# A two-layer gated cross-attention block in float32 by split products: attention steps of 256 tokens in a new written-out order, loads on two queues, and three PSUM banks for the second feed-forward's products

## What was changed

Norms, transposes, the query projection, rope and the outputs become stages of half a group (256 tokens), with a PSUM bank each, and four half-sized buffers hold normalised rows in place of two whole ones. `PLAN` is a written-out table of all stages in one order. Rope's last addition runs on VectorE for the first group. `small` (the identity matrix, biases and gates) gives its last columns to a later load, `late`, and goes out first on ScalarE's queue, with the context and `rope_k`. ScalarE does one small Exp at its start, and TensorE runs 50 products of zeroed tiles ahead of its first stage. In the second feed-forward `up` has three banks and the attention three. The cost in work is this: there are 32 norm stages where there were 18, and the matmuls of the model are the same.

```diff
-def feed_forward():                      # chunk by chunk: delta1 of the last, base1/up0, down two or three behind
-BESIDE = [...]                           # attention of the later groups at given places
+TURN_ON_DVE = (0,)
+WARM = 50
+ORDER = """
+stats.0.0.0 wq0 norm.0.0.0 stats.0.0.1 lnT.0.0.0 wkv0 norm.0.0.1 q.0.0 ctx_stats lnT.0.0.1 rope.0.0 piece.1 kv.0 q.0.1 rope.0.1 qT.0.0 kvT.0
...
+res0.0.1 norm.1.0.0 q.1.0 stats.1.0.1 lnT.1.0.0 norm.1.0.1 rope.1.0 q.1.1 bias.0.0 lnT.1.0.1 rope.1.1
+up0.0.0 qT.1.0 high0.0.0
+up0.0.1 qT.1.1 piece.5 lg.1.0 lg.1.1 stats.0.2.1 lg.1.2 exp.1.0 down.0.0.0 soft.1.0 exp.1.1 exp.1.2 soft.1.1 lg.1.3 stats.0.2.0 exp.1.3
...
+base1.1.0 down.1.0.5 norm.2.3.0
+base1.1.1 down.1.0.6 norm.2.3.1 lnT.3.2.1 delta1.1.0
+base1.1.2 delta1.1.1 down.1.0.7 lnT.2.3.0 lnT.2.3.1
...
+base1.3.5 down.1.3.0 delta1.3.3 down.1.3.1 delta1.3.4
+base1.3.6 down.1.3.2 delta1.3.5
+base1.3.7 delta1.3.6 down.1.3.3 delta1.3.7 down.1.3.4 down.1.3.5 down.1.3.6 down.1.3.7 resf.1.3
+"""
-SIDE_BANKS, ALL_BANKS = 4, 8
+ALL_BANKS, SIDE_BANKS, UP_BANKS = 8, {0: 4, 1: 3}, {0: (4, 5), 1: (3, 4, 5)}
...
-        xn = [sb(f"xn{n}", [P, TILES, D]) for n in range(2)]
+        xn = sb("xn", [P, 4, 2, D])
...
-            sp.dma_start(small[:, :], t_in["small"]).then_inc(in_small, 16)
+            act.dma_start(small[:, :], t_in["small"]).then_inc(in_small, 16)
+            act.dma_start(ctx_rows[:, :, :], t_in["ctx"]).then_inc(in_ctx, 16)
...
+            nc.scalar.activation(first_exp[:, :], minus_half[:, :], ACT.Exp)
...
-                    for c in range(DCH):
-                        act.wait_ge(side_full.sem, side_full.at("lnT", l, g, c))
-                        nc.scalar.activation(T_h[set_of_norm(l, g)][:, c, :], side_of("lnT", l, g, c)[:, :], ACT.Copy).then_inc(xT_hi.sem, 1)
+                    act.wait_ge(side_full.sem, side_full.at("lnT", *key))
+                    nc.scalar.activation(T_h[set_of_norm(l, g)][:, :, HALF[b]], side_of("lnT", *key)[:, :].rearrange("p (c t) -> p c t", c=DCH),
+                                         ACT.Copy).then_inc(xT_hi.sem, 1)
...
+                    if g in TURN_ON_DVE:
+                        dve.wait_ge(rot.sem, rot.at(g, h))
+                        v.tensor_tensor(turned[:, h, :], turned[:, h, :], wide[:, h, :], ALU.add).then_inc(turned_ok.sem, 1)
...
-                    held = back((l, g, c), 2)
+                    bank, held, side = up_of((l, g, c)), up_before((l, g, c)), SIDE_EARLY.get(UP_BANK[l, g, c])
                     if held:
                         sig = second if held[0] else act_ok
                         pe.wait_ge(sig.sem, sig.at(*held))
...
+            pe.wait_ge(memset_ok, POOL_MEMSETS)
+            for _ in range(WARM):
+                mm(banks[ALL_BANKS - 1][0:PAIR - CTX, 0:PAIR], kb_l[:, 0:CTX], kb_h[:, :], start=True, stop=True)
+            pe.wait_ge(in_small, 16)
```

More of the change, by code:

```diff
@@ L60, in set_of_norm @@
     return set_of(l // 2, g)
[L65 to L69, removed]
@@ L72, in attention1 @@
[L72 to L86, removed]
@@ L87 @@
-PIECES_FIRST = 4
-LAG = (2, 3)
-def feed_forward():
[L93 to L106, removed]
@@ L109, in at @@
[L109 to L134, removed]
@@ L136 @@
[L136 to L148, removed]
+TURN_ON_DVE = (0,)
+WARM = 50
+ORDER = """
+stats.0.0.0 wq0 norm.0.0.0 stats.0.0.1 lnT.0.0.0 wkv0 norm.0.0.1 q.0.0 ctx_stats lnT.0.0.1 rope.0.0 piece.1 kv.0 q.0.1 rope.0.1 qT.0.0 kvT.0
+stats.0.1.0 qT.0.1 gates piece.4 lg.0.0 exp.0.0 lg.0.1 norm.0.1.0 lg.0.2 exp.0.1 exp.0.2 soft.0.0 stats.0.1.1 soft.0.1 lg.0.3 soft.0.2 vo.0
@@ new lines @@
+up0.0.4 down.0.0.1 pT.1.3 stats.0.3.1 lnT.0.2.0 lnT.0.2.1 high0.0.3 piece.6 pv.1.1
+up0.0.5 q.2.0 res0.1.1 q.2.1 high0.0.4 stats.1.1.1 rope.2.0 down.0.0.2 down.0.0.3 norm.1.1.0 rope.2.1 vo.1 picks norm.1.1.1 qT.2.0 high0.0.5
+down.0.0.4
+up0.0.6 high0.0.6 qT.2.1 lnT.1.1.0 kp.0 lnT.1.1.1 high0.0.7
+up0.0.7 bias.1.0 lg.2.0 down.0.0.5 stats.0.3.0 exp.2.0
+up0.1.0 soft.2.0 lg.2.1 bias.0.1 high0.1.0 piece.16 exp.2.1
+up0.1.1
+up0.1.2 lg.2.2 down.0.0.6 lg.2.3 down.0.0.7 exp.2.2 resf.0.0 soft.2.1 exp.2.3 stats.2.0.1 lora_a soft.2.2 lora_b.0 down.0.1.0 norm.0.3.0
@@ new lines @@
+pT.2.0 pT.2.1 high0.1.1
+up0.1.3
+up0.1.4 vp.0 pv.2.0 soft.2.3 res0.2.0 pT.2.2 lnT.0.3.0 down.0.1.1 norm.0.3.1 high0.1.2 pT.2.3 q.3.0 stats.1.2.0 stats.2.0.0 norm.1.2.0
+pv.2.1 down.0.1.2 high0.1.3 lnT.0.3.1
+up0.1.5 high0.1.4 down.0.1.3 rope.3.0 high0.1.5 res0.2.1 stats.1.2.1 q.3.1 down.0.1.4 norm.1.2.1 rope.3.1 qT.3.0 bias.2.0 lora_b.1
+up0.1.6 lnT.1.2.0 lnT.1.2.1 high0.1.6 lg.3.0 qT.3.1
+up0.1.7 norm.2.0.0 high0.1.7 vp_low.0
+up0.2.0 exp.3.0 lg.3.1 down.0.1.5 lnT.2.0.0 down.0.1.6 norm.2.0.1 lg.3.2 resf.0.1 lg.3.3 bias.1.1 exp.3.1 exp.3.2 soft.3.0 high0.2.0
@@ new lines @@
+down.0.1.7 piece.8
+up0.2.1 lnT.2.0.1
+up0.2.2 high0.2.1
+up0.2.3 stats.2.1.0 down.0.2.0 soft.3.1 exp.3.3 soft.3.2 pT.3.0 qp.0 pT.3.1 bias.2.1 high0.2.2 high0.2.3 down.0.2.1 pv.3.0 sc.0 res0.3.0
+sc_low.0
+up0.2.4 down.0.2.2 soft.3.3 stats.1.3.0 pT.3.2 piece.9 out.0.0 high0.2.4 pT.3.3 res1.0.0 out.0.1 stats.3.0.0 pv.3.1 res1.0.1
+up0.2.5 norm.1.3.0 norm.2.1.0 norm.3.0.0 res0.3.1
+up0.2.6 high0.2.5 stats.3.0.1
+up0.2.7 stats.1.3.1 lnT.3.0.0 lnT.1.3.0 norm.3.0.1 norm.1.3.1 down.0.2.3 high0.2.6 down.0.2.4 lnT.3.0.1 piece.11 lnT.2.1.0 lnT.1.3.1
@@ new lines @@
+down.0.2.5 piece.10 stats.2.1.1 u.0 norm.2.1.1 high0.2.7
+up0.3.0 high0.3.0 resf.0.2 down.0.2.6 lnT.2.1.1
+up0.3.1 high0.3.1 down.0.2.7
+up0.3.2 piece.13 qp.1 down.0.3.0 stats.2.2.0 down.0.3.1 high0.3.2 sc.1 sc_low.1
+up0.3.3 down.0.3.2 bias.3.0 piece.14
+up0.3.4 high0.3.3 out.1.1 out.1.0 res1.1.1 high0.3.4 res1.1.0 stats.3.1.0 high0.3.5 stats.3.1.1
+up0.3.5 down.0.3.3 piece.15 norm.3.1.0 stats.2.2.1
+up0.3.6 high0.3.6 piece.12 down.0.3.4 kp.1 down.0.3.5 norm.3.1.1 lnT.3.1.0
+up0.3.7 norm.2.2.0 lnT.3.1.1 down.0.3.6 high0.3.7 lnT.2.2.0 bias.3.1
@@ new lines @@
+base1.0.0 norm.2.2.1
+base1.0.1 delta1.0.0 resf.0.3 u.1
+base1.0.2 down.0.3.7 lnT.2.2.1 down.1.0.0 delta1.0.1 qp.2 delta1.0.2
+base1.0.3 vp.1 sc.2 vp_low.1
+base1.0.4 sc_low.2 delta1.0.3 stats.2.3.0 down.1.0.1 out.2.0 out.2.1 res1.2.0
+base1.0.5 stats.3.2.0 down.1.0.2 res1.2.1 delta1.0.4 norm.3.2.0
+base1.0.6 delta1.0.5 down.1.0.3 stats.3.2.1 lnT.3.2.0
+base1.0.7 delta1.0.6 norm.3.2.1 down.1.0.4 delta1.0.7 stats.2.3.1
+base1.1.0 down.1.0.5 norm.2.3.0
+base1.1.1 down.1.0.6 norm.2.3.1 lnT.3.2.1 delta1.1.0
@@ new lines @@
+base1.1.2 delta1.1.1 down.1.0.7 lnT.2.3.0 lnT.2.3.1
+base1.1.3 delta1.1.2 u.2 resf.1.0 qp.3 delta1.1.3
+base1.1.4 down.1.1.0 sc.3
+base1.1.5 sc_low.3 down.1.1.1 delta1.1.4
+base1.1.6 out.3.1 out.3.0 res1.3.0 down.1.1.2 stats.3.3.0 res1.3.1 norm.3.3.0 delta1.1.5 down.1.1.3 delta1.1.6
+base1.1.7 stats.3.3.1 down.1.1.4 lnT.3.3.0
+base1.2.0 delta1.1.7
+base1.2.1 norm.3.3.1 down.1.1.5 delta1.2.0
+base1.2.2
+base1.2.3 down.1.1.6 delta1.2.1 down.1.1.7 resf.1.1
+base1.2.4 delta1.2.2 down.1.2.0 down.1.2.1 lnT.3.3.1
@@ new lines, with stage_of @@
+base1.2.5 delta1.2.3 u.3
+base1.2.6 delta1.2.4 delta1.2.5 down.1.2.2 down.1.2.3
+base1.2.7
+base1.3.0 delta1.2.6 delta1.2.7 down.1.2.4 down.1.2.5 delta1.3.0
+base1.3.1 down.1.2.6
+base1.3.2 resf.1.2 down.1.2.7 delta1.3.1
+base1.3.3 delta1.3.2
+base1.3.4
+base1.3.5 down.1.3.0 delta1.3.3 down.1.3.1 delta1.3.4
+base1.3.6 down.1.3.2 delta1.3.5
+base1.3.7 delta1.3.6 down.1.3.3 delta1.3.7 down.1.3.4 down.1.3.5 down.1.3.6 down.1.3.7 resf.1.3
+"""
+def stage_of(word):
+    kind, *key = word.split(".")
+    return (kind, *(int(k) for k in key))
@@ L149 @@
+PLAN = [stage_of(word) for word in ORDER.split()]
 assert len(PLAN) == len(set(PLAN))
-assert all(place < len(FF_SLOTS) for _, places in BESIDE for place in places)
 TILES_OF = {
-    "lnT": lambda l, g: [("lnT", l, g, c) for c in range(DCH)],
-    "q": lambda g: [("q", g, h) for h in range(2)],
-    "qT": lambda g: [("qT", g, p) for p in range(2)],
+    "lnT": lambda l, g, b: [("lnT", l, g, b)],
+    "q": lambda g, b: [("q", g, b)],
+    "qT": lambda g, b: [("qT", g, b)],
     "lg": lambda g, t: [("lg", g, t)],
@@ L159 @@
     "pT": lambda g, t: [("pT", g, t)],
-    "pv": lambda g, t: [] if t % 2 else [("pv", g, t // 2)],
+    "pv": lambda g, b: [("pv", g, b)],
     "qp": lambda g: [("qp", g, c) for c in range(DCH)],
     "sc": lambda g: [("sc", g)],
-    "out": lambda g: [("out", g, b) for b in range(2)],
+    "out": lambda g, b: [("out", g, b)],
     "u": lambda g: [("u", g)],
@@ L172 @@
 }
-SIDE_BANKS, ALL_BANKS = 4, 8
+ALL_BANKS, SIDE_BANKS, UP_BANKS = 8, {0: 4, 1: 3}, {0: (4, 5), 1: (3, 4, 5)}
+ACC_BANK = 6
 def side_tiles():
-    bank, held, n = {}, {}, 0
-    first = PLAN.index(("up0", 0, 0))
-    before_of = {}
+    bank, held, before_of, early, n, last = {}, {}, {}, {}, 0, ALL_BANKS
+    first, second = PLAN.index(("up0", 0, 0)), PLAN.index(("base1", 0, 0))
     for k, s in enumerate(PLAN):
+        if k == first:
+            early = {b: held[b] for b in held if b >= SIDE_BANKS[0]}
+        if k == second:
```

(159 more changed lines are left out.)

151 lines of the change are left out of this document (59 added, 92 removed).

## The computation

```python
x = x + tanh(g_xattn[0]) * L0_xattn(layernorm(x), ctx, mask)      # rmsnorm, 4 heads of 64, rope, masked softmax
x = x + tanh(g_ffn[0])   * (gelu(layernorm(x) @ w1 + b1) @ w2 + b2)              # 256 -> 1024 -> 256
x = x + tanh(g_xattn[1]) * relu((relu(qp @ kp.T) / 16 + mask1) @ vp)             # qp, kp, vp: relu(x @ W + bias), no softmax
out = 0
for k in range(2):                                                               # two chosen experts of rank 16
    out += top_k_values[k] * (relu(h @ wi.T + (h @ A[k].T) @ B[k].T) @ wo.T)     # h = layernorm(x)
x = x + tanh(g_ffn[1]) * out
```

## Where the time went without the edit

| | |
|---|---|
| median of 3 executions | 387.96 us (386.51 to 389.46) |
| the profiled execution: its own time, its span | 387.12 us, 385.3 us |
| TensorE matmul (PE) | 326.4 us busy, 85% |
| VectorE (DVE), ScalarE (ACT), GpSimd (POOL) | 215.4 us (56%), 181.6 us (47%), 162.0 us (42%) |
| mean granted TensorE clock | 0.956 of full speed |
| chain that ended last, by engine | PE 55%, DVE 17%, ACT 13%, issue 8%, POOL 4%, DMA 1% |

### One profiled run, no edit

How to read it: one execution, slowest core, us unless ns; L and a number is a source line. 1 busy time by engine, 2 the same in 40 slices (tenths; PEclk the granted TensorE clock), 3 DMA queues, 4 the chain that set the end, 5 groups by cost and what they waited for, 6 DMA issues and landing times.

```text
span 385.3 us, 5493 instructions
## 1 busy us (share of the span) xinstructions
PE 326.4 (85%) x1984; PEld 284.3 (74%) x1984; DVE 215.4 (56%) x495; ACT 181.6 (47%) x414; POOL 162.0 (42%) x151
## 2 busy tenths in 40 slices
PE   0767784699997999788977999979989997999995
PEld 0655663688884898577966889868878777788885
DVE  2845461384767468433684648655677564644643
ACT  2436338634489315965345635453435424333331
POOL 2342245764636444246565666122422234233332
PEclk9989696899999999989996999998999999999999
DMA  7900020020000002000201100000001000100101
GB/s 245 371 24 3 0 54 2 27 68 3 0 3 0 2 2 87 0 2 27 56 1 54 29 0 2 0 1 2 0 2 54 3 0 0 56 0 3 54 2 54
DMA packets 8776, 12.46 MB, mean 32 GB/s; under 512 B 839, under 2 KB 5524, under 8 KB 8750
## 3 DMA queue, kind: packets, MB, share of 16 engines
q1 hardware_dynamic: 8750, 12.11, 9.9%
HBM read 10.01 MB, written 2.10 MB: 31 GB/s over the span
## 4 chain that ended last, share of the span: by engine, by line
PE 55%; DVE 17%; ACT 13%; issue 8%; POOL 4%; DMA 1%; DVEq 1%; POOLq 0%; SPq 0%; ACTq 0%
PE up L897 20%; PE side L897 16%; PE ffn_acc L897 15%; ACT probs L581 3%; DVE hid L877 2%; DVE hid L875 2%; DVE st L726 2%; POOL turned L516 2%; DVE T_l L754 2%; ACT r L666 2%; DVE x L856 1%; PE side L933 1%; DMA small<-in_small 1%; ACT xn L564 1%; PE side L1015 1%
## 5 line engine op out<-in xcount | busy, mean ns | idle before, releaser
L522 POOL TENSOR_TENSOR hid_l<-hid,hid_h 128x512 fp32r<-128x512 f32 x64 | 83.4, 1304 | 123.4 <-ACT hid_h L672 88.4
L672 ACT ACTIVATE hid_h<-hid 128x512 fp32r<-128x512 f32 x32 | 20.2, 632 | 73.3 <-DVE hid L877 73.3
L875 DVE TENSOR_SCALAR hid<-up,small 128x512 f32<-128x512 f32 x32 | 24.0, 749 | 31.5 <-PE up L897 31.4
L897 PE MATMUL up<-T_h,w_h 128*128 128x512 f32 x64 | 28.4, 444 | 10.2 <-ACT probs L581 5.2
L897 PE MATMUL ffn_acc<-wo_h,hid_h 128*128 128x256 f32 x128 | 36.2, 283 | 0.8 <-POOL hid_l L522 0.8
L897 PE MATMUL ffn_acc<-w_h,hid_h 128*128 128x256 f32 x128 | 36.8, 288 | 0.0
L897 PE MATMUL ffn_acc<-w_l,hid_h 128*128 128x256 f32 x128 | 36.6, 286 | 0.0
L897 PE MATMUL ffn_acc<-w_h,hid_l 128*128 128x256 f32 x128 | 36.6, 286 | 0.0
L473 POOL TENSOR_TENSOR rstd<-var,minus_half 128x4 f32<-128x4 f32 (+1 forms) x18 | 19.0, 1056 | 40.4 <-DVE var L736 27.5
L897 PE MATMUL ffn_acc<-wo_l,hid_h 128*128 128x256 f32 x128 | 36.0, 281 | 0.0
L897 PE MATMUL ffn_acc<-wo_h,hid_l 128*128 128x256 f32 x128 | 35.9, 281 | 0.0
(11 more groups left out here) (237 smaller groups left out, 927.6 us busy)
## 6 DMA issues: line engine op xcount, KB each, us to landing
r<-in_pieces SPq DMA_DIRECT2D x14, 256.0 KB, 2.7
out_x<-x SPq DMA_DIRECT2D x8, 256.0 KB, 2.2
x<-in_x SPq DMA_DIRECT2D x3, 512.0 KB, 8.2
hid<-in_pieces SPq DMA_DIRECT2D x3, 256.0 KB, 7.2
x<-in_x SPq DMA_DIRECT2D x2, 256.0 KB, 2.7
mask<-in_lora_b SPq DMA_DIRECT2D x1, 512.0 KB, 8.4
rope_q<-in_rope_q SPq DMA_DIRECT2D x1, 384.0 KB, 6.7
mask<-in_mask SPq DMA_DIRECT2D x1, 308.0 KB
```

Of the source, the lines that this page charges most:

```text
L522: nc.gpsimd.tensor_tensor(hid_l[:, s, :], hid[:, s, :], hid_h[:, s, :].bitcast(F32), ALU.subtract).then_inc(hid_lo.sem, 1)
L672: nc.scalar.activation(hid_h[:, s, :], hid[:, s, :], ACT.Copy).then_inc(hid_hi1.sem, 1)
L875: v.tensor_scalar(hid[:, s, :], up[c % 2][:, :], 0.0, small[:, C_V + 1:C_V + 2], ALU.max, ALU.mult).then_inc(second.sem, 1)
L897: return nc.tensor.matmul(out, lhsT, rhs, start=start, stop=stop, skip_group_check=True)
```

## On the chip

The kernel now needs 12.2% less time.

The changed kernel takes 341.88 us as the median of four executions (340.06 to 343.1), where the kernel before took 388.71 us beside it. The ratio is 0.878 (95% interval 0.873 to 0.882), so the kernel is 12.2% faster. The profiled execution took 340.94 us with a span of 339.1 us, where the span before was 385.3 us: 46.2 us less.

What follows compares the result with a forecast made beforehand. It took TensorE to bound the kernel once the feed-forwards run and a chain of small steps to bound the start; 388 - 10 - 6 - 3 - 7 + 2 = 364 us, range 351 to 378 us.

Steps and rivals of the forecast that it cites:

- Start: First 60 us: own queue for `small`, rope's addition on VectorE, halved steps, earlier feed-forward save about 10 of 24.5 us idle.
- Middle: The 175 us after the first 60 us: a finer mix recovers some 6 us of 20.8 us idle.
- Clock: Middle stretch, where the granted clock was 0.94 of full speed: a finer mix recovers about 3 us by clock.
- Second feed-forward: Last 150 us: with three banks `delta1` comes a chunk later, recovering about 7 us of waits for its chunk's relu.
- The 2 us against: Second feed-forward: 14 more norm stages and three attention banks instead of four cost some 2 us.
- The way to the other side: Stages set too early hold up TensorE; middle's idle doubles, rest wins 10 us: near 399 us; slower by over 1%: 0.06.

## Afterwards

### Why the prediction was right on the direction and wrong on the size

The main cause of the measured outcome is the order of the stages in the new table, which puts feed-forward products where TensorE used to wait for the small steps of attention. With the order of before put back, each stage as two half stages, and all else as changed, the kernel took 382.6 us, a ratio of 0.982 where the full change has 0.878: the order, in the presence of the rest, is worth 40.7 us, the rest without it 1.8%.

The prediction expected 364 us, in a range from 351 to 378 us; it took 341.9 us. Nearly all of the 22 us by which it missed lie in three terms of its sum, whose gains stand at the head of the items below: 10.6 us in the middle's idle time, 8.8 us in the clock and 2 us in the added stages.

- **Start, about 10 us of idle time.** The size fits: time without the model's products ahead of the first feed-forward chunk fell from 26.5 us to 15.9 us (10.2 us and the 5.7 us of zero products). The two stretches hold different work, 206 and 171 of the model's products, as part of the second group's attention moved behind that chunk; by the first 60 us of each kernel it is 24.5 us against 16.8 us. The reasons given were of unequal weight. With the loads on one queue again, without the early Exp and without the zero products the kernel took 344.3 us, some 2.5 us more. The zero products were also to lift a clock of 0.91 in the first 60 us, and it was 0.91 after as well. With the second group's logits and first softmax steps put ahead of the feed-forward again it took 350.4 us, 8.5 us more.
- **Middle, 6 us of 20.8 us idle.** This step failed. Idle time between the first chunk of the first feed-forward and the first of the second went from 18.8 us to 2.2 us. The estimate took the one wait of 5.2 us, behind Exp, and little more. The list below the items has two waits for the transposed normalised rows beside it, 4.9 us together, and many shorter ones, and the new order filled nearly all of them with other products that were ready. With the steps of both halves of a group side by side again in the new table, at the place of the second half, the kernel took 365.1 us, with 12.6 us idle there, so in this table the fill also needs each half at a place of its own.
- **Clock, 3 us.** This term was mis-sized. The model's products took 326.4 us before and 314.6 us after, 11.8 us less. Some 9 us of it lie in the middle, an estimate from its 175.7 us and its clock of 0.95 before and 1.00 after. With the old order put back, TensorE's busy time rose by 13.3 us for the same products, and the granted clock fell again and again along the span (0.94 in the middle); in the changed kernel it stays at 1.00 after 45 us. The prediction priced idle time and clock apart, where one brings the other.
- **Second feed-forward, 7 us.** The mechanism, a delta product that waited for its own chunk's relu and now comes later, holds, and the idle time there fell by 7.3 us. Put into the old order in half stages, which had the third bank already, delta products a chunk later (and second products too) brought the kernel from 382.6 us to 372.4 us. With two banks there and four for the attention in the new table the kernel took 364.0 us: first products then waited 16 times, 19.1 us in all, for VectorE to read their bank.
- **The 2 us against, for 14 more norm stages and a bank fewer for attention.** No run measured this term alone, and nothing in the trace after shows such a price: VectorE's busy time rose from 215.4 us to 234.9 us and GpSimd's from 162.0 us to 167.2 us, while TensorE's idle time fell in all three stretches.
- **The way to the other side**, a stage placed too early that holds up GpSimd or ScalarE and through them TensorE, did not come about: the middle's idle time fell where the forecast of 399 us had it double. That placing is touchy shows where stages were moved within the new table: the second group's softmax put ahead of the feed-forward cost 8.5 us, the halves of a group put side by side 23 us.

These are TensorE's costliest waits in the middle of the kernel before, 62 to 237.7 us (total us, times, longest us). For the 6.6 us marked "issue", most of them ahead of the products of attention weights and values, the profile names no releaser:

```profile
PE side L897 <- issue: 6.6, 4, 3.3
PE up L897 <- ACT probs L581: 5.2, 1, 5.2
PE up L897 <- DVE T_l L754: 4.9, 2, 4.5
PE side L897 <- ACT probs L581: 2.4, 1, 2.4
PE side L897 <- DVE lb L714: 2.1, 1, 2.1
```

The clock's part can be read from the trace of before. One wait for the relu of 2.15 us, with dense products ahead of it (12.1 us busy of the 13 us from 245 to 258 us), was followed by matmuls of 0.63 us where the same ones had taken 0.40 us; the columns are start, length, engine, line, operation and, in brackets, the idle time before it:

```profile
259.69 0.51 PE L897 MATMUL up<-u,lbd 96*128 96x512 f32 x1 [2.15 <-ACT r L666]
260.04 0.40 PE L897 MATMUL up<-T_h,wi_h 128*128 128x512 f32 x1
260.27 0.59 PE L897 MATMUL up<-T_l,wi_h 128*128 128x512 f32 x1
260.66 0.63 PE L897 MATMUL up<-T_h,wi_l 128*128 128x512 f32 x1
```

The Trainium skill, in "TensorE: Matmul & The Clock Gate", section "HAM oscillation — how this bites in real kernels", describes the like in a kernel whose waits for DMA, of some 3 to 5 us each, put the clock back to half, so that each next stretch of work starts slow. This trace agrees on the fall, and here a wait of 2.15 us was enough. By the Trainium skill, "PSUM — Partial Sum Buffer", section "Engine vs sequencer instructions", ScalarE, VectorE and GpSimd take their queues strictly in order and matmuls start in program order; no run here tested that rule apart from the kernel.

What stays open: of the 40.7 us of the order, the later delta products are worth some 10 us and the early begin of the feed-forward some 8.5 us, each by a run of its own. The remainder, about 22 us if the two simply add, is laid to the fine mix along the first feed-forward, where the idle time of 17.5 us and the lower clock came back with the old order. This share is argued and not shown: no run took that mix away alone, and putting the halves of a group side by side, which made that stretch 16.2 us longer, changed the mix and the steps at once.

### What to carry to other kernels

Where one engine is busy 85% of the span and independent work is at hand, sum all of its short waits, not just the long ones, and ask for each what ready work could stand there; here 58.9 us without products became 24.5 us. Then price the clock with the waits: it gave another 11.8 us. In this kernel the order leaned on half-sized stages and a spare bank (without them the same table lost 23 us and 22 us), and these, with the changes at the start, gave 1.8% by themselves.
